# A four-layer conditional residual network: rounding of the shared expert's products on ScalarE, its down matmuls one unit later, masked weights loaded in two parts

## The diff under test

- After the product of unit s, VectorE no longer rounds it. ScalarE does, behind the gelu of unit s+1.
- The product has three buffers instead of two; the rounded part and the rest keep two each.
- In unit s TensorE now runs the third down matmul (with the rest) of unit s-3 between the gate and up products, and the first two down matmuls of unit s-2 behind the up product. The last ones move into the half tiles.
- VectorE's other work is laid out anew between the units: the choice of the second expert behind unit 1, the routing steps one to a unit instead of one to two, the masked weights from unit 19 to unit 27. The routing matmuls stand behind unit 7 and unit 16 (before: units 6 and 20).
- ScalarE fills the second half tile's weights after its last shared unit, behind one rounding more.
- The masked weights are loaded back in two halves of their columns, each with a semaphore, and TensorE's loop over the last 32 tiles of layer 1 is two loops of 16, each behind one half.
- VectorE's loops over the tiles of layer 1 are written out, 9 rounds of four tiles; GpSimd's loop over the shared units and TensorE's helper are written out by unit number.
- The warming matmuls ahead of layer 2 are 5 instead of 7.

```diff
@@ -166,6 +166,8 @@
         hid_buf = sb("hid_buf", [P, 4, UNIT])
         wide_act = act_buf[:].rearrange("p (a b) c -> p a (b c)", a=2)
         wide_hid = hid_buf[:].rearrange("p (a b) c -> p a (b c)", a=2)
+        third_hid = sb("third_hid", [P, BANK])
+        shared_hid = [wide_hid[:, 0, :], wide_hid[:, 1, :], third_hid[:]]
         lora_h, lora_hi, lora_lo = wide_hid, hid_hi, hid_lo
 
 
@@ -369,9 +371,11 @@
             sp.wait_ge(gu_done, U_K)
             sp.wait_ge(gate_filled, NF)
             sp.wait_ge(up_filled, NF - 2)
-            for n in range(PARTS):
-                sp.dma_start(masked[rows * n:rows * (n + 1)], masked_dram[0:rows]).then_inc(masked_loaded, 16)
-            sp.dma_start(masked[KP - 1:KP], masked_dram[rows:rows + 1]).then_inc(masked_loaded, 16)
+            for k in range(2):
+                o = slice(k * D // 2, (k + 1) * D // 2)
+                for n in range(PARTS):
+                    sp.dma_start(masked[rows * n:rows * (n + 1), o], masked_dram[0:rows, o]).then_inc(masked_loaded[k], 16)
+                sp.dma_start(masked[KP - 1:KP, o], masked_dram[rows:rows + 1, o]).then_inc(masked_loaded[k], 16)
 
             for m in range(SH_T - 1):
                 cols = slice(m * BANK, (m + 1) * BANK)
@@ -408,11 +412,11 @@
                 nc.gpsimd.memset(v[:, TOK:], 0.0).then_inc(pads_cleared, 1)
 
 
-            def split_hidden(s, j, first=False):
+            def split_hidden(s):
                 pool.wait_ge(hid_rounded, s + 1)
-                if not first:
+                if s >= 2:
                     pool.wait_ge(dn_done, 2 * s - 2)
-                nc.gpsimd.tensor_tensor(hid_lo[:, j, :], wide_hid[:, j, :], hid_hi[:, j, :].bitcast(F32),
+                nc.gpsimd.tensor_tensor(hid_lo[:, s % 2, :], shared_hid[s % 3], hid_hi[:, s % 2, :].bitcast(F32),
                                         ALU.subtract).then_inc(hid_split, 1)
 
 
@@ -422,11 +426,8 @@
                                     ALU.subtract).then_inc(up_split, 1)
             iota(block_less_l1, [[0, NT], [-1, BT]], base=-B, per_row=1).then_inc(consts_made, 1)
             iota(dummy[:, QK:], [[0, NT], [1, BT]], base=B).then_inc(consts_made, 1)
-            for s in range(2):
-                split_hidden(s, s, first=True)
-            with pool.Fori(1, (SH_T - 1) * C0 // 2) as i:
-                for j in range(2):
-                    split_hidden(2 * i + j, j)
+            for s in range((SH_T - 1) * C0):
+                split_hidden(s)
 
 
             def gather_x(j, cols, blocks=range(BK)):
@@ -468,7 +469,7 @@
             pool.wait_ge(tables_ready, 1)
             pool.wait_ge(pads_cleared, 2)
             for c in range(C0):
-                split_hidden((SH_T - 1) * C0 + c, c % 2)
+                split_hidden((SH_T - 1) * C0 + c)
                 if c < 2:
                     gather_half(c)
             gather_half(2)
@@ -546,13 +547,22 @@
                                      y_bf.rearrange("p (j g) -> p j g", j=PARTS).unsqueeze(2).to_broadcast(
                                          [P, PARTS, PARTS, E]), ACT.Copy).then_inc(choice_ready, 1)
 
+            def round_hidden(s):
+
+                act.wait_ge(hid_ready, 2 * s + 2)
+                if s >= 2:
+                    act.wait_ge(hid_split, s - 1)
+                nc.scalar.activation(hid_hi[:, s % 2, :], shared_hid[s % 3], ACT.Copy).then_inc(hid_rounded, 1)
+
             def tile_shared(t, j):
                 for c in range(C0):
                     gelu_shared(t * C0 + c, c % 2)
+                    if (t, c) != (0, 0):
+                        round_hidden(t * C0 + c - 1)
                     if (t, c) == (0, 2):
                         act.wait_ge(consts_made, 3)
                         nc.scalar.activation(iota_ps, iota_q, ACT.Copy).then_inc(iota_moved, 1)
-                    if (t, c) == (1, 0):
+                    if (t, c) == (1, 1):
                         spread_cond()
                     if c == 1:
                         round_x(t + 1, 1 - j)
@@ -575,10 +585,9 @@
             act.wait_ge(skills_loaded, 32)
             for c in range(C0):
                 gelu_shared((SH_T - 1) * C0 + c, c % 2)
+                round_hidden((SH_T - 1) * C0 + c - 1)
                 if c == 1:
                     fill_half(0)
-                if c == 3:
-                    fill_half(1)
 
 
             def gelu(u, q):
@@ -588,10 +597,13 @@
 
             def half_tiles():
 
+                fill_half(1)
                 for u in range(2 * NH):
                     gelu(U_H + u, u % 4)
-                    if u in (0, 1, 5, 7, 9):
-                        fill_half((0, 1, 5, 7, 9).index(u) + 2)
+                    if u == 0:
+                        round_hidden(SH_T * C0 - 1)
+                    if u in (1, 2, 5, 7, 9):
+                        fill_half((1, 2, 5, 7, 9).index(u) + 2)
                     if u == 8:
                         fill_hi(0, tile_experts(act, 0, 1)[0])
                     if u == 10:
@@ -876,12 +888,10 @@
                 dve.wait_ge(act_done, 2 * s + 2)
 
                 dve.wait_ge(gu_done, 3 if first and s == 0 else 2 * s + 2)
-                if not first:
-                    dve.wait_ge(hid_split, s - 1)
-                V.tensor_tensor(wide_hid[:, j, :], ps[:, G_BANK + 2 * j + 1, :], wide_act[:, j, :],
+                if s >= 3:
+                    dve.wait_ge(hid_split, s - 2)
+                V.tensor_tensor(shared_hid[s % 3], ps[:, G_BANK + 2 * j + 1, :], wide_act[:, j, :],
                                 ALU.mult).then_inc(hid_ready, 2)
-                dve.wait_ge(hid_ready, 2 * s + 2)
-                V.tensor_copy(hid_hi[:, j, :], wide_hid[:, j, :]).then_inc(hid_rounded, 1)
 
             def out_shared(t, j):
                 cols = bass.ds(t * BANK, BANK)
@@ -908,21 +918,16 @@
             step(V.tensor_copy(shared_dn_hi[:], raw_shared_dn))
             V.tensor_tensor(shared_dn_lo[:], raw_shared_dn, shared_dn_hi[:].bitcast(F32),
                             ALU.subtract).then_inc(down_split, 1)
+            work_shared(0, 0, 0, first=True)
+            V.tensor_copy(ones_r[:], ones[:, 0:1])
+            V.memset(y_rep[:, KP - 1:KP], 1.0)
+            work_shared(0, 0, 1, first=True)
             choose_second()
-            V.memset(y_rep[:, KP - 1:KP], 1.0)
+            work_shared(0, 0, 2, first=True)
             split_cond(0)
-            work_shared(0, 0, 0, first=True)
-            V.tensor_copy(ident_bf[:], ident[:])
-            V.tensor_copy(ones_r[:], ones[:, 0:1])
-            work_shared(0, 0, 1, first=True)
+            work_shared(0, 0, 3, first=True)
             split_cond(1)
-            work_shared(0, 0, 2, first=True)
             split_cond(2).then_inc(cond_split, 1)
-            for s in range(3, 7):
-                work_shared(s // C0, s // C0 % 2, s % C0, first=s < C0)
-            weigh()
-            work_shared(1, 1, 3)
-            read_counts()
 
             def mask_l2():
                 dve.wait_ge(l2_loaded, 16)
@@ -932,28 +937,37 @@
                 for s in range(first, last + 1):
                     work_shared(s // C0, s // C0 % 2, s % C0)
 
-            shared_units(8, 8)
+            shared_units(4, 5)
+            V.tensor_copy(ident_bf[:], ident[:])
+            weigh()
+            shared_units(6, 8)
+            read_counts()
+            shared_units(9, 9)
             positions()
-            shared_units(9, 10)
+            shared_units(10, 10)
             count_terms()
-            shared_units(11, 12)
+            shared_units(11, 11)
             set_positions()
-            shared_units(13, 14)
+            shared_units(12, 12)
             places(0)
-            shared_units(15, 16)
+            shared_units(13, 13)
             places(1)
-            shared_units(17, 18)
+            shared_units(14, 14)
             places_l1().then_inc(place_ready, 1)
-            shared_units(19, 21)
+            shared_units(15, 17)
             tables()
+            shared_units(18, 19)
+            mask_l2()
+            shared_units(20, 21)
+            step(V.tensor_copy(l2_parts[:, 0], raw_l2))
             shared_units(22, 23)
-            mask_l2()
-            shared_units(24, 25)
-            step(V.tensor_copy(l2_parts[:, 0], raw_l2))
-            shared_units(26, 26)
             step(V.tensor_tensor(raw_l2, raw_l2, l2_parts[:, 0], ALU.subtract))
+            shared_units(24, 24)
+            step(V.tensor_copy(l2_parts[:, 1], raw_l2))
+            shared_units(25, 26)
+            step(V.tensor_tensor(raw_l2, raw_l2, l2_parts[:, 1], ALU.subtract))
             shared_units(27, 27)
-            step(V.tensor_copy(l2_parts[:, 1], raw_l2))
+            V.tensor_copy(l2_parts[:, 2], raw_l2).then_inc(masked_split, 1)
 
 
             def split_half(j, half, expert):
@@ -1025,7 +1039,7 @@
                     if u in (0, 2):
                         dve.wait_ge(hid_split, SH_T * C0 - 1 + u // 2)
                     hidden(U_H + u, u % 4)
```

(98 more changed lines are left out.)

## The computation

```python
def L0(x, router_logits, skill_gate, skill_up, skill_down, shared_gate, shared_up, shared_down):
    # mlp(x, g, u, d) = (gelu_tanh(x @ g) * (x @ u)) @ d
    w, sel = top_k(softmax(router_logits), 2); w = w / w.sum(-1)        # 2 of 8 experts for each block
    dense_w = zeros((B, 8)).at[b, sel].add(w)
    return sum_e dense_w[:, e] * mlp(x, skill_gate[e], skill_up[e], skill_down[e]) \
        + mlp(x, shared_gate, shared_up, shared_down)                  # the shared expert, inner 512

def L1(x, onehot, ...):                                                # one expert for each block
    e = argmax(onehot)
    return (silu(x @ W_up[e].T + b_up[e]) * (x @ W_gate[e].T + b_gate[e])) @ W_down[e].T + b_down[e]

def L2(x, y, weight, mask, bias):
    w_bot = einsum('bg,got->bot', y, weight * mask)                    # one 128x128 matrix for each block
    return einsum('bnt,bot->bno', x, w_bot) + bias

def L3(x, w, W_base, b_base, As, Bs):
    return x @ W_base.T + b_base + 2 * einsum('bter,eor,be->bto', einsum('btc,erc->bter', x, As), Bs, w)

# x: 128 blocks x 32 rows x 128, float32; cond_8: 128 x 8
x = x + L0(x, cond_8, ...)
x = x + L1(x, cond_8, ...)
x = x + L2(x, cond_8, ...)
x = x + L3(x, cond_8, ...)
```

## The kernel as it stood

| what | value |
|---|---|
| time, median of 3 runs | 354.06 us (352.34 to 354.83) |
| profiled execution | 353.04 us, span 351.3 us |
| granted TensorE clock | 1.00 of full speed in every slice |
| TensorE matmul busy | 338.4 us (96%), 2494 matmuls |
| VectorE busy | 286.0 us (81%) |
| ScalarE busy | 226.0 us (64%) |
| GpSimd busy | 201.2 us (57%) |

### Profiler output for the unedited kernel

One profiled execution on the slowest core, in us unless ns is written; L12 is line 12 of the kernel. 1 busy time (PEld: TensorE's weight loads), 2 busy tenths in 40 slices (PEclk: granted clock), 3 DMA queues, 4 the chain that ended last, 5 costly groups with the idle time before them and its releaser, 6 DMA issues.

```text
span 351.3 us, 10334 instructions
## 1 busy us (share of the span) xinstructions
PE 338.4 (96%) x2494; PEld 303.8 (86%) x2494; DVE 286.0 (81%) x827; ACT 226.0 (64%) x531; POOL 201.2 (57%) x566
## 2 busy tenths in 40 slices
PE   7899999979999999999999999999989999999996
PEld 6688777757989999999999999999979999997774
DVE  5978996999677988888888888889757988985554
ACT  4333332335557777777777777776578888857773
POOL 5566664759344777777777777775265552006530
PEclk9999999999999999999999999999999999999999
DMA  7999000004000000000000000001730000000113
GB/s 239 448 421 390 0 0 3 1 0 96 0 3 0 5 0 0 0 0 0 0 0 0 0 0 0 0 0 45 153 76 1 0 0 0 0 0 6 62 60 119
DMA packets 7106, 18.68 MB, mean 53 GB/s; under 512 B 3813, under 2 KB 4197, under 8 KB 6629
## 3 DMA queue, kind: packets, MB, share of 16 engines
q1 hardware_dynamic: 6798, 18.05, 14.7%
q10 hardware_dynamic: 288, 0.39, 0.3%
HBM read 15.52 MB, written 2.92 MB: 52 GB/s over the span
## 4 chain that ended last, share of the span: by engine, by line
PE 70%; POOL 3%; DVE 2%; issue 2%; POOLq 1%; ACT 0%; DVEq 0%
PE ps L1332 16%; PE ps L1279 9%; PE ps L1322 9%; PE ps L1323 9%; PE ps L1324 9%; PE ps L1286 4%; PE ps L1302 3%; PE ps L1428 2%; PE ps L1372 2%; PE ps L1313 1%; POOL late L491 1%; PE ps L1447 1%; PE ps L1437 1%; POOL hid_lo L415 1%; POOLq L316 1%
## 5 line engine op out<-in xcount | busy, mean ns | idle before, releaser
L1332 PE MATMUL ps<-hid_buf,slot_down 128*128 128x256 f32 x256 | 75.8, 379 | 0.0
L967 DVE TENSOR_TENSOR hid_buf<-ps,act_buf 128x256 f32<-128x256 f32 x142 | 56.4, 415 | 22.9 <-ACT act_buf L586 21.1
L415 POOL TENSOR_TENSOR hid_lo<-hid_buf,hid_hi 128x512 fp32r<-128x512 f32 x32 | 45.4, 1419 | 28.9 <-DVE hid_hi L884 28.9
L586 ACT ACTIVATE act_buf<-ps 128x256 f32<-128x256 f32 x142 | 50.5, 377 | 16.9 <-PE ps L1324 7.7
L538 ACT ACTIVATE act_buf<-ps 128x512 f32<-128x512 f32 x32 | 19.1, 598 | 48.4 <-PE ps L1205 48.4
L1322 PE MATMUL ps<-x_hi,slot_hi 128*128 128x256 f32 x128 | 47.5, 371 | 0.8 <-DVE slot_lo L961 0.8
L1322 PE MATMUL ps<-x_hi,shared_hi 128*128 128x256 f32 x128 | 47.7, 373 | 0.0
L989 DVE SCALAR_TENSOR_TENSOR x<-ps,w_skill,x 128x32 f32 x256 | 45.6, 239 | 0.4 <-PE ps L1332 0.4
L434 POOL COPY slot_x<-arena 128x32 f32 x196 | 45.1, 277 | 0.2 <-issue 0.2
L444 POOL TENSOR_TENSOR x_lo<-slot_x,x_hi 128x256 fp32r<-128x256 f32 x32 | 23.8, 745 | 37.3 <-ACT x_hi L566 37.3
L1279 PE MATMUL ps<-late,slots 128*128 (+1 forms) x304 | 41.9, 282 | 1.8 <-POOL late L491 1.6
(11 more groups left out here) (221 smaller groups left out, 873.7 us busy)
## 6 DMA issues: line engine op xcount, KB each, us to landing
skill_gu<-in_skill_gate_up_dram SPq DMA_DIRECT2D x1, 4096.0 KB, 15.9
l_w<-in_l_dram SPq DMA_DIRECT2D x1, 3092.0 KB, 27.6
skill_gu<-masked_weight SPq DMA_DIRECT2D x3, 768.0 KB
arena<-in_x_dram SPq DMA_DIRECT2D x8, 256.0 KB, 5.7
arena<-in_skill_down_dram SPq DMA_DIRECT2D x1, 2048.0 KB, 20.7
out_dram<-l_w SPq DMA_DIRECT2D x7, 256.0 KB, 2.0
masked_weight<-arena SPq DMA_DIRECT2D x1, 768.0 KB, 5.0
arena<-in_l_dram SPq DMA_DIRECT2D x1, 576.0 KB, 6.7
```

What stands on the lines that cost most here:

```text
L415: nc.gpsimd.tensor_tensor(hid_lo[:, j, :], wide_hid[:, j, :], hid_hi[:, j, :].bitcast(F32), ALU.subtract).then_inc(hid_split, 1)
L586: nc.scalar.activation(act_buf[:, q, :], ps[:, G_BANK + q, 0:UNIT], ACT.Gelu_apprx_tanh).then_inc(act_done, 1)
L967: V.tensor_tensor(hid_buf[:, q, :], ps[:, G_BANK + q, UNIT:2 * UNIT], act_buf[:, q, :], ALU.mult).then_inc(hid_ready, 1)
L1332: T.matmul(ps[:, Y_BANK + 1 - j, 0:KC], slot_dn[j][:, bass.ts(c, D)], hid_buf[:, c, :], start=c == 0, stop=c == C0 - 1).then_inc(dn_done, 1)
```

## Measured

Faster: a run takes 2.6% less time than it did.

The changed kernel takes 344.52 us (median of 4 runs, 344.38 to 345.59) against 354.35 us before: 9.8 us less, ratio 0.9737 (95% interval 0.9700 to 0.9774). The forecast was 348.7 us, range 346.6 to 352.0. The direction held, the size did not.

What follows compares the result with a forecast made beforehand. TensorE was taken to bound the kernel, 338.4 of 351.3 us busy, so gains must come from its idle time. Sum: 354.06 - 4.6 (shared expert) - 1.3 (split load) + 0.5 (costs) = 348.7 us, range 346.6 to 352.0.

Steps and rivals of the forecast that it cites:

- VectorE bounds the last third of the shared expert, not TensorE: Shared expert: VectorE holds TensorE up; from 65 to 80 us VectorE is 14.4 of 15 us busy.
- About 6 us of standstill in the shared expert, of which 4.6 us come back: Shared expert: TensorE's waits and hidden gaps make about 6 us; moving the rounding to ScalarE brings 4.6 us back.
- the discount of 1.4 us: Shared expert: only 4.6 of 6 us return, as masked-weight steps of 1.2 to 2.0 us still delay some products.
- one unit more of slack: Shared expert: the product's low part gets one more unit of slack; no size of its own.
- 52 matmuls where 66 fit, from 65 to 80 us: Shared expert, masked weights also being made: TensorE said to start 52 matmuls where 66 fit.
- The standstill of 1.56 us in layer 1: Second layer: TensorE waits for the masked weights, which the trace blames on a copy; loading by column halves returns 1.3 us.
- Costs of 0.5 us for the second loop and the later fill: Layer 1's second loop and ScalarE's later fill of the second half tile may cost 0.5 us.
- The written-out loop beside the path: Layer 1: VectorE's unrolled loop is beside the path; no term in the sum.
- The rival: Layer 1: code fetches under the masked-weight load stall VectorE 1 us or more, giving 358 us; slower by over 1%: 0.06.
- The base of the sum: Whole kernel: the 354.06 us from which the forecast took its gains and to which it added its cost.

## Looking back

### Why the prediction was right in direction and too small in size

**The main cause.** Moving the rounding of the shared expert's products from VectorE to ScalarE made the kernel faster. Alone, put into the kernel before together with the third buffer, it took the time from 354.3 to 349.2 us (5.1 of the 9.8 us). With it alone undone in the changed kernel, VectorE rounding each product one unit later, the time was back at 354.3 us, ratio to before 1.0011 (0.9978 to 1.0044). In between, with the routing and masked-weight steps spaced as before, the rounding's place made 7.1 us (351.96 against 344.89 us). In both kernels with VectorE rounding again it stands one unit behind the product, where the kernel before has it straight behind. What that place alone costs was not run, and neither was the third buffer by itself.

**The whole, in single steps.** From the kernel with the rounding alone moved (349.2 us) to the changed kernel (344.5 us) are 4.7 us. Undone one at a time in the changed kernel, the two loads of the masked weights cost 2.2 us (346.76 us), the later down matmuls 2.1 us (346.65 us) and the new spacing 0.4 us (344.89 us, inside the noise): 4.7 us in sum. These medians mix executions of different granted clock. By those at 1.00 (0.999 or more) alone, few as they are, the steps are 1.2 to 2.7 us for the two loads, 2.1 us for the down matmuls and nothing for the spacing, whose undoing gave 343.9 us.

Point by point:

- *VectorE bounds the last third of the shared expert, not TensorE: right.* From 60 to 75 us TensorE ran 52 matmuls in the kernel before and 68 in the changed one, there with no idle time. Between the gates of units 21 and 31 the changed kernel gained 4.6 us; with the rounding alone moved it was 3.3 us.
- *About 6 us of standstill in the shared expert, of which 4.6 us come back: this is the step that failed.* The trace has 6.8 us back by the first skill tile, 0.7 us of it ahead of unit 4. So the standstill was sized well and all of it came back; the discount of 1.4 us, for masked steps of 1.2 to 2.0 us that would still delay a product, was wrong. With VectorE relieved those steps fit between the products: from 16 to 96 us the waits view of the changed kernel shows no wait of TensorE. The rounding alone already gave 5.4 us by the first skill tile, more than the 4.6 us forecast for everything in this stage. The later down matmuls had no term of their own, only "one unit more of slack"; undone they cost 1.7 us by the same place and 2.1 us in the median, mostly in pieces under 0.2 us ahead of the matmul that reads the rest of the product. The trace before had named 1.3 us of waits there, and its starts show 2.6 us.
- *52 matmuls where 66 fit, from 65 to 80 us: a wrong reading.* The 52 adds three stretches that each also count what was running at their start; 48 start in the 15 us. The 6 us were added up from the waits and not from this number.
- *The standstill of 1.56 us in layer 1 belongs to the load of the masked weights, though the trace named a copy: right.* With the load in one part the changed kernel stood still 1.54 us there again and took 2.2 us more; with the rounding alone moved, the trace named the load itself. The term was 1.3 us; the traces show a lead of 1.7 us arising there.
- *Costs of 0.5 us for the second loop and the later fill: wrong, there were none to be seen.* After the first half tile the lead only grows, from 6.1 to 8.6 us.
- *The written-out loop beside the path: right.* With it and one load, layer 1 up to layer 2 took 64.6 us against 64.8 us before. The rival, that fetching its code under the load would stall VectorE, did not happen.
- *The base of the sum.* The terms were read from a profiled execution of 353.04 us, at a clock of 1.00 after its first microseconds, and taken off a median of 354.06 us. Between the profiled executions the gain is 8.7 us. The last 1.1 us of the 9.8 fit the clock of the single executions, which was noted for the 26 of the kernel before that were timed beside the experiments: twelve had a mean of 0.999 or more and took 352.4 to 353.5 us (median 352.8), eight had 0.994 or 0.995 and took 354.3 to 355.7 us, six had 0.989 or 0.990 and took 356.1 to 356.4 us. All four of the changed kernel had 1.000. At a clock of 1.00 the gain is then about 8.2 us, and the rounding alone gives 5.3 us of it (one execution, 347.42 us), so the main cause does not hang on this. The kernel with the rounding alone undone, all ten executions at 1.000, is by that measure 1.5 us slower than the kernel before.

**Why the parts are worth different amounts in different company.** The close spacing, harmless with ScalarE rounding, cost 2.4 us with VectorE rounding (354.34 against 351.96 us; the traces have 2.3 us by the first skill tile), so the rounding was worth 9.8 us there and 7.1 us in the old spacing. With VectorE rounding and the old spacing, the later down matmuls and the two loads together gave 2.4 us in the median. The traces part this: the first skill tile starts 1.4 us later than in the kernel before, and 2.1 us are gained in layer 1, where the two loads act. So one unit more of slack did not make up for a rounding that comes one unit later from a busy VectorE, while behind ScalarE's rounding the same slack gave 2.1 us. What the slack gives with VectorE rounding straight behind the product, no run shows.

**On moving work between the two engines.** The Trainium skill's page "Perfetto Trace Analysis", section "Optimizing Scalar/DVE Operations", says that where VectorE is saturated it may make sense to move work that either engine can do to ScalarE, even though VectorE is faster at it where one of its performance modes is available. The runs agree: 626 ns on ScalarE for 613 ns on VectorE, and 5.1 us gained.

### What to carry to other kernels

Where one engine is behind, move its work first, and then look at slack: here a unit more of it paid 2.1 us behind the move, in pieces mostly too small to be named as waits. Where a row's starts are spaced more widely than in an undisturbed row, add up the missing time over the row and reckon with all of it coming back; here about 6 us were counted, and 6.0 us came back from unit 4 on. When a wait is blamed on an engine that was done long ago, look for a load that gates the same instruction. Look at the granted clock of the single executions before a difference of medians is shared out among parts.

### What the runs showed of the hardware that was not expected

**GpSimd's subtraction holds up VectorE.** VectorE's busy time fell by 12.1 us (286.0 to 273.9), not by the 19.6 us of its 32 roundings. Part of the difference is that its subtraction which makes the rest of x took 1138 ns on average over its eight times in the changed kernel, and 684 ns before and with VectorE rounding again: 3.6 us in all. A 128x8 operation added 1.0 us. The other 3 us are not accounted for; VectorE's records overlap, and busy time counts an overlap once. Timelines of the changed kernel, VectorE first, then GpSimd:

```profile
11.03 1.38 DVE L753 TENSOR_TENSOR x_lo<-arena,x_hi 128x512 fp32r<-128x512 f32 x1 [0.53 <-ACT x_hi L527]
12.32 1.25 DVE L776 SCALAR_TENSOR_TENSOR arena<-arena 128x8 f32<-128x8 f32 x1
13.61 0.17 DVE L777 TENSOR_TENSOR arena<-arena 128x8 f32<-128x8 f32 x1
```

```profile
10.55 1.30 POOL L419 TENSOR_TENSOR hid_lo<-hid_buf,hid_hi 128x512 fp32r<-128x512 f32 x1 [1.67 <-ACT hid_hi L555]
12.13 1.42 POOL L419 TENSOR_TENSOR hid_lo<-hid_buf,hid_hi 128x512 fp32r<-128x512 f32 x1 [0.27 <-ACT hid_hi L555]
```

The 128x8 operation ends at 13.57 us, with GpSimd's subtraction (13.55 us); before, it took 0.22 us. The two together push the second expert's choice back and the product of unit 2 to 14.74 us, which is the 1.4 us wait that ate the lead at the start. The 128x8 operation took as long (1.3 us) with VectorE rounding in the new spacing, so its delay comes with its new place behind unit 1; the slower subtraction of x comes with ScalarE's rounding, also in the old spacing (1096 ns). The Trainium skill's page "SBUF — State Buffer", section "SBUF: two separate sides", has VectorE and GpSimd share one pair of ports as an exclusive lock for a whole instruction, for VectorE operations with two SBUF inputs against a GpSimd operation that reads SBUF. The trace agrees: both operations named here have two such inputs, and the 128x8 one ends 0.02 us behind GpSimd's.

**A standstill can cost twice.** In the kernel with ScalarE's rounding alone and one load, TensorE stood still 2.14 us for the load, and the granted clock then fell to 0.50, that is from the 2.4 to the 1.2 GHz level. TensorE's timeline and the stretches:

```profile
257.28 2.07 PE L1279 MATMUL ps<-late,slots 128*128 x8 [2.14 <-DMA skill_gu<-masked_weight]
...
260.42 1.22 PE L1279 MATMUL ps<-late,slots 128*128 x8
```

```profile
256.00:258.00 2.00, 0.72 (x3) 0.73 (x4) 0.18 (x1) 0.11 (x1) 1.05 (x8) 0.81 0.00 0
258.00:260.00 2.00, 2.00 (x12) 1.94 (x11) 0.00 (x0) 0.62 (x2) 1.32 (x8) 0.50 0.00 0
```

The first group took 2.07 us instead of 1.15 us, and layer 1 up to layer 2 took 66.8 us against 64.6 us in the changed kernel with one load, whose standstill of 1.54 us left the clock at 1.00. The same happened near the start in the changed kernel with the old spacing: behind a standstill of 1.77 us the clock was at 0.50 from 12.7 to 16.1 us, with matmuls 0.43 us apart in place of 0.23 us. The length of the standstill does not decide it alone: with VectorE rounding in the old spacing TensorE stood still 1.76 us at the same place, and the clock stayed at 1.00.

**What the new spacing may be good for.** Of the 22 executions of kernels with the new spacing none had a mean clock under 0.998. Of the 44 with the old spacing, 26 of them the kernel before, 21 had 0.995 or less, and took 1 to 4 us longer than the others of their kernel. That the spacing is the reason is not shown, as some of these kernels differ in more than that. Where in the kernel before the clock falls no trace shows, as its profiled execution kept it; the start and the load are the two places where other traces show it, and executions at 0.990 lose about twice what those at 0.995 do (3.4 against 2.0 us).

**The first matmuls run at either of two rates, and these are the two levels of the clock.** In the kernel before the nine matmuls from 5.94 us on start some 0.43 us apart, in the changed kernel mostly 0.23 us apart. The windows show 1.00 in both, but the trace's own record of the clock begins only with the first stretch at full clock. That is at 9.73 us in the kernel before, and at 9.74 and 10.23 us in the two experiments that began slowly (VectorE rounding in the new spacing; one load); in the changed kernel and the four other experiments it is at 4.6 to 6.1 us. The slow matmuls are spaced as those at 0.50 in the trace above, which says that they ran at the 1.2 GHz level. It went with no kind of kernel. The changed kernel with one load starts with the same instructions as the changed kernel; there the slow row moved the gate of unit 2 from 9.86 to 11.01 us. It may be the rest of the spread between executions.
